# Row-factor products as stacked fp32r products, first taps from two queues, and a new order of GpSimd's work

## The edit

The diagonal becomes an fp32r tile of 128 partitions, cleared at the start; its partitions 0 to 31 hold the diagonal of the factors' fp32r part and 32 to 63 that of what the rounding left. One fp32r product with ones of 128 x 128 then sums both. On GpSimd a diagonal now takes three operations instead of one. In GpSimd's order block 1's diagonal stands behind block 0's end values. Three of the six copies of the first half of block 0's taps are issued by ScalarE, ahead of its load of the Silu table and its pieces. The constants gain 32 columns.

```diff
-        ones = sb("ones", [CH, P])
+        ones = sb("ones", [P, P], F32R)
+        last_parts = sb("last_parts", [2 * CH, BLOCKS, TB], F32R)
+        eyes = const[0:2 * CH, EYES:CONST_COLS]
...
-            diag = [sb(f"diag_{L}", [CH, TB, CH], F32, early) for L in range(BLOCKS)]
+            diag = [sb(f"diag_{L}", [P, TB, CH], F32R, early) for L in range(BLOCKS)]
...
         def style_rows(pe, L, b):
 
             pe.wait_ge(ones_ready, 1)
+            pe.wait_ge(below_diagonals, BLOCKS)
             pe.wait_ge(sems[L].diagonal, 1)
             MM(b[:, :], ones[:], diag[L][:].rearrange("p b o -> p (b o)"), start=True, stop=True
                ).then_inc(sems[L].row_factors, 1)
...
         def diagonal(pool, L):
+
             pool.wait_ge(const_in, 16)
+            pool.wait_ge(below_diagonals, BLOCKS)
             pool.wait_ge(demodulated, L + 1)
-            eye = ident[0:CH, 0:CH].unsqueeze(1).to_broadcast([CH, TB, CH])
-            last = dj[0:CH, L * LAYERS + 3, :].unsqueeze(2).to_broadcast([CH, TB, CH])
-            G.tensor_tensor(diag[L][:], eye, last, ALU.mult).then_inc(sems[L].diagonal, 1)
+            high = last_parts[:, L, :]
+            low = last_parts[CH:2 * CH, L, :]
+            G.tensor_copy(high, dj[0:2 * CH, L * LAYERS + 3, :]).then_inc(sems[L].split, 1)
+            pool.wait_ge(sems[L].split, 1)
+            G.tensor_tensor(low, dj[CH:2 * CH, L * LAYERS + 3, :], low.bitcast(F32), ALU.subtract
+                            ).then_inc(sems[L].split, 1)
+            pool.wait_ge(sems[L].split, 2)
+            eye = eyes.unsqueeze(1).to_broadcast([2 * CH, TB, CH])
+            both = high.bitcast(F32).unsqueeze(2).to_broadcast([2 * CH, TB, CH])
+            G.tensor_tensor(diag[L][0:2 * CH], eye, both, ALU.mult).then_inc(sems[L].diagonal, 1)
...
                 for c in range(RAWS):
                     load_piece(sp, c)
-                for hh in range(2):
-                    shift_taps(sp, 0, hh)
+                shift_taps(sp, 0, 0, SHIFTS[::2])
+                shift_taps(sp, 0, 1)
...
                 G.memset(seeds[0], 0.0).then_inc(below_seeds, 1)
                 for L in range(BLOCKS):
+                    G.memset(diag[L][:].bitcast(F32), 0.0).then_inc(below_diagonals, 1)
+                for L in range(BLOCKS):
                     second_lifts(pool, L, Link(pool, sems[L].lift2))
                 first_matrix(G, pool, 1)
+                first_ends(pool)
                 diagonal(pool, 1)
-                first_ends(pool)
                 bias_factors(pool)
...
                 group_factors(act)
+                shift_taps(act, 0, 0, SHIFTS[1::2])
                 nc.scalar.activation(warm[:, 1:2], zero_raw[0:PICK_ROWS, 0:1], ACT.Silu)
...
-                V.memset(ones[:], 1.0).then_inc(ones_ready, 1)
+                V.memset(ones[:].bitcast(F32), 1.0).then_inc(ones_ready, 1)
...
+    const[:, EYES:CONST_COLS] = np.tile(np.eye(CH, dtype=f), (J, 1))
```

More of the change, by code:

```diff
@@ L92 @@
 COEF, IDENT, PICK = 0, 2 * KT * TL, 2 * KT * TL + P
-CONST_COLS = PICK + P
+EYES = PICK + P
+CONST_COLS = EYES + CH
 W2R, W4, LIFT1, LIFT3A = 0, KT * CH, (KT + 1) * CH, (KT + 1 + TL) * CH
@@ L122, in __init__ @@
         self.vec = sem("vec")
+        self.split = sem("split")
         self.diagonal = sem("diagonal")
@@ L220, in build @@
         third_in = top.enter_context(nc.semaphore("third_in"))
+        below_diagonals = top.enter_context(nc.semaphore("below_diagonals"))
         lift2_padded = top.enter_context(nc.semaphore("lift2_padded"))
@@ L230, in build @@
         ident = const[:, IDENT:PICK]
-        pick_raw = const[0:PICK_ROWS, PICK:CONST_COLS]
-        ones = sb("ones", [CH, P])
+        pick_raw = const[0:PICK_ROWS, PICK:EYES]
+        ones = sb("ones", [P, P], F32R)
+        last_parts = sb("last_parts", [2 * CH, BLOCKS, TB], F32R)
+        eyes = const[0:2 * CH, EYES:CONST_COLS]
         pick = sb("pick", [PICK_ROWS, P], F32R)
@@ L1382, in shared_layouts @@
     const[:, IDENT:PICK] = np.eye(P, dtype=f)
-    pick = const[0:PICK_ROWS, PICK:CONST_COLS]
+    const[:, EYES:CONST_COLS] = np.tile(np.eye(CH, dtype=f), (J, 1))
+    pick = const[0:PICK_ROWS, PICK:EYES]
     for at in (0, LOW):
```

## The program it belongs to

```python
def _layer(x, style, w, b, mw, mb, typ):
    s = style @ mw.T + mb
    weight = SCALE * w * s[:, None, :, None]
    demod = lax.rsqrt(jnp.sum(weight * weight, axis=(2, 3)) + EPS)
    weight = weight * demod[:, :, None, None]
    ...   # 'same', 'upsample' (then blur), 'same', 'downsample' (after blur)

x = x + _L0_ffn_ref(_L0_cond_ref(x, cond_512, ...), L0_ffn_w_gate_up, L0_ffn_w_down)
x = x + _L1_ffn_ref(_L1_cond_ref(x, cond_512, ...), L1_ffn_up, L1_ffn_down, L1_ffn_perm)
```

## The kernel as it stood

| | |
|---|---|
| time, median of 3 runs | 186.99 us (185.97 to 187.51) |
| span of the profiled execution, slowest of 8 cores | 181.5 us (178.5 to 181.5) |
| the profiled execution's own time | not recorded |
| TensorE busy | 170.7 us (94%) |
| VectorE, ScalarE, GpSimd busy | 77.7, 54.0, 72.9 us |
| share of the chain that ended last | PE 78%, DVE 6%, DMA 6%, ACT 4%, issue 2% |
| granted TensorE clock, mean of a core | 0.988 to 1.000 |

### One profiled run, no edit

How to read it: one execution, slowest core, us unless ns; L and a number is a source line. 1 busy time by engine, 2 the same in 40 slices (tenths; PEclk the granted TensorE clock), 3 DMA queues, 4 the chain that set the end, 5 groups by cost and what they waited for, 6 DMA issues and landing times.

```text
span 181.5 us, 2531 instructions; the slowest of 8 cores (178.5 to 181.5 us)
## 1 busy us (share of the span) xinstructions
PE 170.7 (94%) x970; PEld 134.5 (74%) x970; DVE 77.7 (43%) x192; ACT 54.0 (30%) x95; POOL 72.9 (40%) x77
## 2 busy tenths in 40 slices
PE   7699999998999999999999999999999999999980
PEld 6598567987878888888888888887788899765310
DVE  7668899337433223213030303503343583732350
ACT  6232293005404143318131323011200003517540
POOL 4587750099300764481735537940000000260052
PEclk9999999999999999999999999999999999999999
DMA  6599737954389997345040000000023338262023
GB/s 123 170 260 269 274 110 202 215 146 135 81 206 255 244 282 227 77 145 176 3 128 0 0 0 4 0 0 0 0 116 101 103 115 190 78 161 70 0 100 135
DMA packets 15244, 22.24 MB, mean 123 GB/s; under 512 B 1824, under 2 KB 10656, under 8 KB 14976
## 3 DMA queue, kind: packets, MB, share of 16 engines
q1 hardware_dynamic: 12032, 13.49, 28.4%
q10 hardware_dynamic: 2560, 6.49, 12.5%
q0 software_dynamic: 640, 2.10, 3.6%
HBM read 14.99 MB, written 3.15 MB: 100 GB/s over the span
## 4 chain that ended last, share of the span: by engine, by line
PE 78%; DVE 6%; DMA 6%; ACT 4%; issue 2%; SPq 1%; POOLq 1%; POOL 1%; ACTq 0%; DVEq 0%
PE bank L892 14%; PE bank L893 14%; PE bank L891 14%; PE bank L819 8%; PE bank L633 3%; ACT hid L1214 3%; DVE rows L796 3%; PE bank L1138 3%; DMA style<-in_style 2%; PE bank L1123 2%; DMA xin<-x_rows 2%; PE bank L540 2%; PE bank L541 2%; PE bank L827 1%; PE bank L534 1%
## 5 line engine op out<-in xcount | busy, mean ns | idle before, releaser
L887 POOL TENSOR_TENSOR u_lo<-raw,u_hi 128x1024 fp32r<-128x1024 f32 (+1 forms) x11 | 26.5, 2413 | 47.6 <-ACT d_hi L881 36.6
L893 PE MATMUL bank<-z_hi,u_lo 128*128 128x512 f32 (+1 forms) x84 | 32.7, 390 | 0.0
L891 PE MATMUL bank<-z_hi,u_hi 128*128 128x512 f32 (+1 forms) x84 | 32.7, 389 | 0.0
L892 PE MATMUL bank<-z_lo,u_hi 128*128 128x512 f32 (+1 forms) x84 | 32.7, 389 | 0.0
L1270 DVE TENSOR_TENSOR hid<-hid,bank 128x512 f32<-128x512 f32 (+1 forms) x11 | 7.6, 688 | 57.2 <-PE bank L893 57.2
L819 PE MATMUL bank<-taps,xin 128*126 128x128 f32 (+1 forms) x192 | 23.9, 277 | 0.7 <-issue 0.4
L819 PEld LDWEIGHTS bank<-taps,xin 128*126 128x126 f32 (+1 forms) x192 | 22.2, 190 | 2.7 <-issue 2.7
L982 POOL DMA_INDIRECT picked<-x_columns,pcol_i x4 | 4.0, 1006 | 38.4 <-DMA x_columns<-columns 37.6
L892 PEld LDWEIGHTS bank<-z_lo,u_hi 128*128 128x128 f32 (+1 forms) x84 | 15.6, 185 | 3.5
L891 PEld LDWEIGHTS bank<-z_hi,u_hi 128*128 128x128 f32 (+1 forms) x84 | 15.6, 185 | 3.5
L893 PEld LDWEIGHTS bank<-z_hi,u_lo 128*128 128x128 f32 (+1 forms) x84 | 15.6, 185 | 3.5
(11 more groups left out here) (150 smaller groups left out, 238.8 us busy)
## 6 DMA issues: line engine op xcount, KB each, us to landing
raw<-in_gu ACTq DMA_DIRECT2D x7, 512.0 KB, 4.7
raw<-in_dn ACTq DMA_DIRECT2D x7, 256.0 KB, 6.8
raw<-in_gu SPq DMA_DIRECT2D x3, 512.0 KB, 7.8
taps<-taps SPq DMA_DIRECT2D x8, 192.0 KB, 3.5
taps<-taps SPq DMA_DIRECT2D x4, 288.0 KB, 3.7
xin<-in_xc SPq DMA_DIRECT2D x1, 1024.0 KB, 8.2
res<-in_xr SPq DMA_DIRECT2D x1, 1024.0 KB, 7.3
x_rows<-res SPq DMA_DIRECT2D x4, 256.0 KB, 2.7
```

What stands on the lines that cost most here:

```text
L887: last = G.tensor_tensor(low, src, high.bitcast(F32), ALU.subtract)
L891: MM(dst, a_hi, b_hi, start=first, stop=False)
L892: MM(dst, a_hi, b_lo, start=False, stop=False)
L893: return MM(dst, a_lo, b_hi, start=False, stop=final)
```

## Measured

The edit hardly moved the run time (+0.49%).

Timed beside each other, the kernel before took 187.18 us (median of 20 runs) and the changed kernel 188.19 us (20 runs). The ratio is 1.0049 with a 95% interval of 1.0028 to 1.0071: slower by half a per cent, where 185.6 us and 0.7% faster had been forecast. 188.19 us lies above the forecast range, which ended at 187.3.

The account below looks back on a forecast made before the run. Two limits were taken to meet at 31 us: TensorE's work and the sixth tap copy. Cutting 1.5 us and about 2.2 us from them was to start the convolution 1.4 us earlier: 187.0 - 1.4 = 185.6 us, range 184.3 to 187.3.

Parts of the forecast that it names:

- three of six tap copies on a second queue take about 2.2 us off the taps' arrival: Block 0's first-half taps: issuing three of six copies from another queue lands them about 2.2 us earlier.
- less whatever the shared DMA engines give back: Proviso on the taps' 2.2 us gain: sharing DMA engines returns some of it; no size given.
- 1.5 us less work on TensorE brings the convolution 1.4 us nearer: Before block 0's first convolution: two row-factor products each lose 0.74 us, so it starts 1.4 us earlier, near 29.6.
- some of: At block 1's seed: TensorE, 0.74 us earlier, would wait for GpSimd for part of that time.
- GpSimd's diagonal: On GpSimd: each diagonal grows by two small operations; the second's end moves little against its product at 25.24.
- The way to a slower kernel that the prediction priced, at 188.2 us: GpSimd's added operations take near a microsecond each; block 1's row factors and seeds come over 1 us later: 188.2 us.
- what follows shifts as a whole: Behind the first convolution: everything moves 1.4 us earlier together, since the dense products up to the end are TensorE's.

## Looking back

### Why the prediction was wrong

**The main cause of the measured loss is the second queue for the first taps.** Put alone into the kernel before, it gave 1.0041 (1.0017 to 1.0065) and made the first convolution start 7.63 us after the first tap issue instead of 6.66. Taken out of the whole change, it left 1.0000 (0.9972 to 1.0027), against 1.0049 for the whole, which was timed in an earlier session against the kernel before of that session. In the whole change the convolution started 7.87 us after the first tap issue, 1.2 us later than before; the measured loss was 1.0 us.

**The step that failed first: "three of six tap copies on a second queue take about 2.2 us off the taps' arrival".** It took three issue times of 0.74 us off, as if the taps' arrival followed the issuing one for one. With the two queues alone the first half's six issues were over 3.28 us after the first one, with one queue 4.27 us (means of eight cores): 1.0 us of issuing was saved, not 2.2. But the last of the six copies landed after 7.54 us instead of 6.51, and the convolution started 0.09 us behind that landing on every core.

Part of it is that the two queues start slowly together. With the two queues alone the third issue took 1.46 to 1.82 us on SyncE and 1.69 to 1.90 us on ScalarE on all eight cores, where the third of one queue took 0.63. In the first 3 us after the first issue core 3 moved 82 GB/s with two queues and 136 GB/s with one, and only then more, 295 against 245. The windows are of the two queues alone, then of the kernel before run again (the last two columns are DMA share and GB/s):

```profile
22.64:25.64 3.00, 3.00 (x15) 1.71 (x12) 2.79 (x10) 0.00 (x0) 1.07 (x6) 1.00 0.48 82
25.64:27.14 1.50, 1.50 (x10) 1.34 (x10) 1.39 (x4) 1.16 (x1) 0.00 (x0) 1.00 1.00 295
```

```profile
23.59:26.59 3.00, 3.00 (x15) 1.71 (x12) 2.79 (x10) 2.99 (x6) 1.13 (x7) 1.00 0.45 136
26.59:28.09 1.50, 1.50 (x10) 1.34 (x10) 1.39 (x4) 1.50 (x3) 0.00 (x0) 1.00 0.95 245
```

The other part is the second half's six copies, which SyncE reached 1.0 us earlier (3.38 us after the first issue instead of 4.37) and which then ran beside the first half's. Holding them back until the first half had landed brought the convolution from 7.63 to 7.08 us after the first issue, and the median landing on core 3 from 4.8 to 3.7 us. So 0.55 us of the delay went with the second half; the other 0.42 us stayed with two queues issuing together and nothing behind them (80 GB/s in the first 3 us there too), and what makes that start slow was not tried. The clause "less whatever the shared DMA engines give back" named a cost and gave it no size; the cost was larger than the gain. The Trainium skill says in "DMA: Bandwidth & Descriptors", section "Issuing engines are not separate DMA queues", that transfers started by different engines run on the same 16 DMA engines and interleave, and that issuing from several engines saves only the sequencer's time for issuing. The trace agrees on the sharing, with the DMA share at 1.00 while both queues' copies moved; of the issue time 1.0 us was saved here, and the taps still landed 1.0 us later.

**The second step that failed: 1.5 us less work on TensorE brings the convolution 1.4 us nearer.** The price was right: each row-factor product fell from 1.05 us to about 0.3 of TensorE's time. But TensorE's being busy without a gap did not make it the limit. With the stacked products alone the first tap issue came 9.44 us after block 0's first step began (9.49 in the kernel before of the same session) and TensorE had finished its work ahead of the convolution 6.61 us after that issue (6.64); its idle time in between went from 0.15 to 1.86 us. Ahead of the tap issue runs VectorE's chain: on the changed kernel's core 3 it works with hardly a pause from 16.76 us to 21.5 us on the scalings, the second block's demodulation and the row scales, and keeps the first half's result 0.51 us after that. TensorE's slow products had been lying in its shadow. This timeline of VectorE shows it:

```profile
18.31 0.54 DVE L404 RECIPROCAL dj<-dj 128x64 f32<-128x64 f32 x1
...
19.66 0.56 DVE L407 SCALAR_TENSOR_TENSOR dj<-va,dj 128x64 f32<-128x64 f32 x1
20.25 0.45 DVE L441 TENSOR_TENSOR tab<-dj,sj 128x16 f32<-128x16 f32 x1
...
20.82 0.69 DVE L528 TENSOR_TENSOR last_scale<-bank,tab 128x512 f32<-128x512 f32 x1
22.02 2.17 DVE L606 TENSOR_TENSOR taps<-bank,last_scale 128x256 f32<-128x256 f32 x6 [0.51 <-DVE last_scale L528]
```

In the kernel before the same instruction waited as long, 0.53 us, and there the profile names TensorE's last products of block 0's composition (L572):

```profile
21.54 0.69 DVE L513 TENSOR_TENSOR last_scale<-bank,tab 128x512 f32<-128x512 f32 x1
22.77 2.17 DVE L591 TENSOR_TENSOR taps<-bank,last_scale 128x256 f32<-128x256 f32 x6 [0.53 <-PE bank L572]
```

With the stacked products these were done 0.8 us before the instruction started, and the wait was still 0.51 us.

The second place is block 1's seed, the first matrix of its composition, made on GpSimd after the last style factors: TensorE waited about 1.0 us for it (mean of the eight cores) in every kernel with the stacked products and nothing filled in. That wait had been forecast in kind, but only as "some of" 0.74 us.

**The step that held: GpSimd's diagonal.** Its two added operations take 0.19 and 0.21 us. The way to a slower kernel that the prediction priced, at 188.2 us, was that they take near a microsecond each; that did not happen, and that 188.19 us were measured is a coincidence, with another cause. The new order even helps: block 1's product starts 2.68 us after the seed product with it and 3.20 without it (means of eight cores, one queue in both), and TensorE is ready 0.16 us sooner. The times, 1.0000 and 1.0034, have overlapping intervals, so no gain of the order is claimed, and the order was not run by itself.

**The step that held, but for the clock: what follows shifts as a whole.** From the first convolution to the gated products 20.07 us passed before, 20.06 with the stacked products alone, 20.09 with the two queues alone. It fails only where the clock falls: on cores 2 and 4 of the whole change's profile the first convolution began after idle times of 1.93 and 2.23 us, its 24 products took 4.53 us instead of 2.89 at a granted clock of 0.50, TensorE's lower level, and the stretch took 21.7 us. The Trainium skill's page "TensorE: Matmul & The Clock Gate", section "HAM oscillation — how this bites in real kernels", tells of kernels whose waits for transfers bring the half clock back; the trace agrees on these two cores. They are the slowest two of the eight, 186.9 and 185.5 us. How much of the ratio of 1.0049 is this cannot be said: neither the stacked products alone nor the two queues alone showed a half clock there, and useless products that filled the gaps removed it but delayed the convolution as much. Cores 0 and 5 of the whole change had the half clock from 23.2 to 26.6 us, behind 1.27 us of waiting for block 1's seed. One core of the kernel with all taps on one queue had it there too, behind 1.26 us, and that kernel still measured 1.0000.

**What is most likely not the change's doing: the 0.81.** The 5.4 us between the spans of the two first profiles come for the most part from the gated products at a clock of 0.81 to 0.82: on the slowest core block 0's dense products, from the first gated to the last of its second matrix, took 94.8 us, where they took 90.3 us on every core of the seven other profiles. The kernel with the gaps filled, which holds the whole change, had 1.00 throughout them in a session where the kernel before took 183.52 us; the kernel before took 187.18 us where it was timed beside the change. It is therefore most likely a difference between the sessions and not between the kernels; no trace of the kernel before that took 187 us is on record to show it.

### What to carry to other kernels

An engine that is busy without a gap is not yet the limit: before pricing a shorter instruction, follow what starts the next transfer or product on the other engines, and look for the shadow that the long instruction lay in. Before splitting a group of copies over two queues, ask what the first queue will issue in the freed slots. Here it put the next group's copies beside the first's, and, together with the slow start of two queues, the group that everything waited for landed a microsecond later. Put a size on every cost that a saving shares its path with, and if there is none, say which way it would turn the result.

### What was not expected of the hardware

- With two queues issuing at the same moment the third issue of each took 1.5 to 1.9 us on all eight cores; three issues took 3.15 to 3.3 us on ScalarE, as against about 2.1 for the first three of SyncE alone. A single queue has such issues too, but seldom: in 6 of the 32 core traces with one queue one issue, the sixth or seventh, took 1.2 to 1.9 us, and in the other 26 none took more than 0.81 us.
- Waits of 1.26 and 1.27 us for block 1's seed were followed by a granted clock of 0.50 on three cores, while six other core traces with waits of 1.22 to 1.28 us there stayed at 1.00.
- Eight cores ran the dense gated products at a granted clock of 0.81 in one session and at 1.00 in another. The Trainium skill's page "TensorE: Matmul & The Clock Gate", section "Seeing it yourself", describes a limiter that holds a die at 13/16 of the clock, 81%, when three or more of its cores run dense products. The trace of the whole change agrees on the level, but the clock was back at 1.00 on every core at 73.8 to 75.8 us, in the middle of the products, and fell again later on six of the eight. The traces of the later session, with eight cores in the same products at 1.00, do not agree.
